# Another order of the setup: adjacency, degrees and edge list

### Which function is being tuned?

```python
# layer 0: A_hat from A + I and its degrees; two linear layers with batch norms over all 64 graphs
# layer 1:
deg = A.sum(0) + A.sum(1) - diagonal(A)
L = diag(deg) - A
L_norm = rsqrt(deg)[:, None] * L * rsqrt(deg)[None, :]
_, U = eigh(L_norm)                       # U is needed whole
out = U @ (relu(U.T @ x @ W1 + b1) @ W2 + b2)
# layer 2: attention over the edges (src, dst), softmax per source, with log(A[src, dst])
# layer 3: two graph convolutions and four small LSTMs
```

### What was edited?

The adjacency is loaded first, then the first 256 columns of the constants (both identities), then the rest of them. Ten small loads of bias rows (`v_rows`) go from the scalar engine's queue to the sync engine's, ahead of x. The degrees are computed before the edge list is waited for. `dst_1h`, `src_b` and the first copy of transposed weights move on the scalar engine from the setup into turn 0, and the edge matmuls move behind the steps' own ones. Four memsets go from VectorE to GpSimd. The semaphores of the two square roots are shared; their counts are the only thing that differs there.

```diff
@@ -403,8 +403,9 @@
         @block.sync
         def _(sp):
 
-            sp.dma_start(con[:, :], a["constants"]).then_inc(s["con_loaded"], 16)
-            sp.dma_start(adj_n[:, :], a["adj"]).then_inc(s["con_loaded"], 16)
+            sp.dma_start(adj_n[:, :], a["adj"]).then_inc(s["adj_loaded"], 16)
+            sp.dma_start(con[:, 0:E], a["constants"][:, 0:E]).then_inc(s["adj_loaded"], 16)
+            sp.dma_start(con[:, E:CCOLS], a["constants"][:, E:CCOLS]).then_inc(s["con_loaded"], 16)
             blocks = [(WB_W1, a["L0_gnn_W1"].rearrange("(k p) d -> p k d", p=P), 2),
                       (WB_W2, a["L0_gnn_W2"].rearrange("p (k d) -> p k d", k=2), 2),
                       (WB_LIN, a["L2_gnn_W_lin"].unsqueeze(1), 1), (WB_VAL, a["L2_gnn_W_val"].unsqueeze(1), 1),
...
@@ -413,6 +414,13 @@
                       (WB_HH, a["L3_gnn_Whh"].rearrange("s (g p) d -> p (s g) d", p=P), 16)]
             for at_, src, k in blocks[0:2]:
                 sp.dma_start(w_nat[:, at_:at_ + k, :], src).then_inc(s["w0_loaded"], 16)
+            rows_ = [(VR_B1, "L0_gnn_b1", 2), (VR_G1, "L0_gnn_g1", 2), (VR_BE1, "L0_gnn_be1", 2), (VR_B2, "L0_gnn_b2", 1),
+                     (VR_G2, "L0_gnn_g2", 1), (VR_BE2, "L0_gnn_be2", 1), (VR_L1B1, "L1_gnn_b1", 1)]
+            for r, name, k in rows_:
+                sp.dma_start(v_rows[r:r + k, :], a[name].rearrange("(k d) -> k d", k=k)).then_inc(s["v_loaded"], 16)
+            sp.dma_start(v_rows[VR_A:VR_A + 1, :], a["L2_gnn_a"].rearrange("(o h) d -> o (h d)", o=1)).then_inc(s["v_loaded"], 16)
+            sp.dma_start(v_rows[VR_BIH:VR_BIH + 16, :], a["L3_gnn_bih"].rearrange("s (g d) -> (s g) d", d=P)).then_inc(s["v_loaded"], 16)
+            sp.dma_start(v_rows[VR_BHH:VR_BHH + 16, :], a["L3_gnn_bhh"].rearrange("s (g d) -> (s g) d", d=P)).then_inc(s["v_loaded"], 16)
             for k in range(4):
                 n = B // 4
                 sp.dma_start(x[:, k * n:(k + 1) * n, :], a["x"][k * n:(k + 1) * n].rearrange("b n d -> n b d"))\
...
@@ -456,17 +464,17 @@
 
             def graph_matrices():
 
-                pe.wait_ge(s["con_loaded"], 32)
+                pe.wait_ge(s["adj_loaded"], 32)
                 pe.wait_ge(s["ones_set"], 1)
 
                 mm(bank[1][:, 0:1], adj_n[:, :], ones[:, 0:1], start=True, stop=True).then_inc(s["pe_cols"], 1)
                 pe.wait_ge(s["edge_cols"], 1)
                 tr(bank[6][:, 0:2 * EC], s_flt[:, :], con[0:2 * EC, 0:2 * EC]).then_inc(s["edge_cols"], 1)
-                weights_transposed(0, 4)
                 pe.wait_ge(s["deg_ready"], 1)
                 tr(bank[5][:, P:2 * P], rot2[:, :], ident).then_inc(s["scaled_turned"], 1)
                 pe.wait_ge(s["scaled2"], 1)
                 tr(bank[5][:, 0:P], lap[:, :], ident).then_inc(s["scaled_turned"], 1)
+                weights_transposed(0, 4)
                 pe.wait_ge(s["deg_ready"], 2)
                 tr(bank[2][:, 0:P], rot[:, :], ident)
                 tr(bank[2][0:1, P:2 * P], sc[:, 8:9], ident)
...
@@ -753,11 +761,10 @@
             def first_turn():
 
                 h0, h1, h2, h3 = steps_of(0)
-                edges_sources()
                 pe_rows(h0)
                 pe_again(h0)
+                edges_sources()
                 pe_w(0)
-                edges_targets()
                 pe_col(h1)
                 pe_shifted(h0)
                 pe_rank(h0)
...
@@ -766,6 +773,7 @@
                 kept_fast(2, 2)
                 pe_off(0)
                 pe_diagonals(0)
+                edges_targets()
                 edges_ends()
                 pe_rows(h1)
                 pe_again(h1)
...
@@ -1231,13 +1239,6 @@
                 act.dma_start(s_int[0:EC, :], a["L2_gnn_src"].rearrange("(c e) -> c e", c=EC)).then_inc(s["edges_loaded"], 16)
                 act.dma_start(s_int[EC:2 * EC, :], a["L2_gnn_dst"].rearrange("(c e) -> c e", c=EC)).then_inc(s["edges_loaded"], 16)
                 act.dma_start(e_int[:, :], a["L2_gnn_src"].partition_broadcast(P)).then_inc(s["edges_loaded"], 16)
-                rows_ = [(VR_B1, "L0_gnn_b1", 2), (VR_G1, "L0_gnn_g1", 2), (VR_BE1, "L0_gnn_be1", 2), (VR_B2, "L0_gnn_b2", 1),
-                         (VR_G2, "L0_gnn_g2", 1), (VR_BE2, "L0_gnn_be2", 1), (VR_L1B1, "L1_gnn_b1", 1)]
-                for r, name, k in rows_:
-                    act.dma_start(v_rows[r:r + k, :], a[name].rearrange("(k d) -> k d", k=k)).then_inc(s["v_loaded"], 16)
-                act.dma_start(v_rows[VR_A:VR_A + 1, :], a["L2_gnn_a"].rearrange("(o h) d -> o (h d)", o=1)).then_inc(s["v_loaded"], 16)
-                act.dma_start(v_rows[VR_BIH:VR_BIH + 16, :], a["L3_gnn_bih"].rearrange("s (g d) -> (s g) d", d=P)).then_inc(s["v_loaded"], 16)
-                act.dma_start(v_rows[VR_BHH:VR_BHH + 16, :], a["L3_gnn_bhh"].rearrange("s (g d) -> (s g) d", d=P)).then_inc(s["v_loaded"], 16)
 
             def weights_stored(g, k):
 
...
@@ -1291,7 +1292,9 @@
                 act.wait_ge(s["edge_cols"], 3)
                 edge_columns(0, src_1h)
                 edge_places()
-                edge_columns(1, dst_1h)
+
+            def edge_rows_hot():
+
                 for c in range(EC):
                     t = f(src_b[:, c, :], ones[:, :], ACT.Copy, scale=s_col[:, c:c + 1])
                 t.then_inc(s["edge_hot"], 1)
...
@@ -1495,11 +1498,16 @@
 
                 h0, h1, h2, h3 = steps_of(i)
                 act_row(h0)
+                if i == 0:
+                    edge_columns(1, dst_1h)
                 turn_ended(i - 1)
                 act_length(step_after(h0))
                 act_w(i)
                 act_copied(h0)
                 act_column(step_after(h0))
+                if i == 0:
+                    edge_rows_hot()
+                    weights_stored(0, 4)
                 hidden_saved(a_before(i, 1), 0)
                 act_off(i)
                 act_row(h1)
...
@@ -1761,7 +1769,6 @@
             table_for(ACT.Sqrt)
             degrees()
             edge_hots()
-            weights_stored(0, 4)
             eigenvectors()
             layer1()
             layer2()
...
@@ -1916,6 +1923,10 @@
                 pool_scaled(step_after(h3))
                 pool_kept(step_after(h3))
 
+            pool.memset(kept[:, :, :], 0.0)
+            pool.memset(reflectors[:, :, :, :], 0.0)
+            pool.memset(h_rows_sb[:, :, :], 0.0)
+            pool.memset(hv[:, :, :], 0.0).then_inc(s["rows_set"], 1)
             pool_lead(0)
             pool_scaled(0)
             pool_kept(0)
...
@@ -1976,29 +1987,28 @@
             def graph_matrices():
 
                 DEG, DG, DINV, DHAT, RS_, POS = [sc[:, k:k + 1] for k in (0, 1, 2, 3, 8, 4)]
-                dve.wait_ge(s["edges_loaded"], 48)
-                copy(s_flt[:, :], s_int[:, :]).then_inc(s["edge_cols"], 1)
-                dve.wait_ge(s["con_loaded"], 32)
+                dve.wait_ge(s["adj_loaded"], 32)
                 link(tt(tmp[:, 0:P], adj_n[:, :], ident, ALU.mult))
                 link(dve.tensor_reduce(DG, tmp[:, 0:P], AX.X, ALU.add))
                 link(dve.tensor_reduce(RS_, adj_n[:, :], AX.X, ALU.add))
                 dve.wait_ge(s["pe_cols"], 1)
-
                 link(stt(DEG, bank[1][:, 0:1], RS_, DG, ALU.add, ALU.subtract))
 
                 link(ts(DHAT, DEG, 1.0, None, ALU.add))
                 link(ts(POS, DEG, 0.0, None, ALU.is_gt))
-                ts(DINV, DEG, 1e-30, None, ALU.max).then_inc(s["deg_in"], 1)
-                dve.wait_ge(s["edge_cols"], 2)
-                link.mark(copy(s_col[:, :], bank[6][:, 0:2 * EC]))
-                link.mark(copy(sum_st[:, :], e_int[:, :]))
-                link.settle()
-                stt(rank[:, 0, :], s_col[:, 0:EC], -float(E), con[:, C_KEY:C_KEY + EC], ALU.mult, ALU.add).then_inc(s["edge_cols"], 1)
-                dve.wait_ge(s["deg_std"], 1)
+                ts(DINV, DEG, 1e-30, None, ALU.max).then_inc(s["root_in"], 1)
+                dve.wait_ge(s["edges_loaded"], 48)
+                copy(s_flt[:, :], s_int[:, :]).then_inc(s["edge_cols"], 1)
+                dve.wait_ge(s["root_out"], 1)
                 link(dve.reciprocal(sc[:, 2:4], sc[:, 2:4]))
                 link(tt(DINV, DINV, POS, ALU.mult))
                 link(stt(rot2[:, :], ident, DEG, adj_n[:, :], ALU.mult, ALU.subtract))
                 ts(rot2[:, :], rot2[:, :], DINV, None, ALU.mult).then_inc(s["deg_ready"], 1)
+                dve.wait_ge(s["con_loaded"], 16)
+                link.mark(copy(sum_st[:, :], e_int[:, :]))
+                dve.wait_ge(s["edge_cols"], 2)
+                link(copy(s_col[:, :], bank[6][:, 0:2 * EC]))
+                stt(rank[:, 0, :], s_col[:, 0:EC], -float(E), con[:, C_KEY:C_KEY + EC], ALU.mult, ALU.add).then_inc(s["edge_cols"], 1)
                 stt(sum_st[:, :], sum_st[:, :], float(E), iota, ALU.mult, ALU.add).then_inc(s["edge_cols"], 1)
                 link(tt(rot[:, :], adj_n[:, :], ident, ALU.add))
                 dve.wait_ge(s["scaled_turned"], 1)
...
@@ -2020,6 +2030,7 @@
```

(25 more changed lines are left out.)

### What did one profiled run look like?

The page is one execution under the profiler, slowest core; times in us unless marked ns, Lnnn a source line. Parts: engine busy times, 40 slices in busy tenths (PEclk is TensorE's granted clock), DMA queues, the critical chain, the costliest instruction groups (busy, mean ns, idle before and its releaser), DMA issues.

```text
span 448.0 us, 8854 instructions; the slowest of 8 cores (436.9 to 448.0 us)
## 1 busy us (share of the span) xinstructions
PE 398.3 (89%) x2274; PEld 308.9 (69%) x2274; DVE 320.5 (72%) x1411; ACT 283.1 (63%) x980; POOL 172.6 (39%) x634
## 2 busy tenths in 40 slices
PE   1798999989999899887799999999899989989994
PEld 1587777767777676665567666676777868857993
DVE  4776558988879896789468877878965755634555
ACT  1754457777767775674768778777454552476674
POOL 0254536667556665455244545545520000001110
PEclk9998569999989989895979999999999999999998
DMA  7981000000000000000000000000000000000001
GB/s 160 263 251 37 1 2 1 3 0 2 2 2 2 1 3 1 2 1 1 2 1 2 2 2 2 2 2 2 2 2 0 2 2 0 1 0 0 1 2 48
DMA packets 6915, 9.07 MB, mean 20 GB/s; under 512 B 672, under 2 KB 3664, under 8 KB 6864
## 3 DMA queue, kind: packets, MB, share of 16 engines
q1 hardware_dynamic: 6626, 8.35, 6.7%
q10 hardware_dynamic: 238, 0.16, 0.7%
HBM read 7.93 MB, written 0.52 MB: 19 GB/s over the span
## 4 chain that ended last, share of the span: by engine, by line
PE 65%; DVE 11%; ACT 8%; SPq 7%; issue 5%; POOL 2%; DMA 1%; DVEq 0%; ACTq 0%; POOLq 0%
PE bank L543 6%; PE bank L553 6%; PE bank L1178 5%; PE bank L533 4%; PE bank L670 4%; PE bank L701 3%; SPq L418 3%; PE bank L660 3%; PE bank L677 3%; PE bank L1186 3%; SPq L421 2%; PE bank L702 2%; PE bank L971 2%; PE bank L688 2%; PE bank L588 2%
## 5 line engine op out<-in xcount | busy, mean ns | idle before, releaser
L1934 POOL COPY hid_t<-feat_t 128x128 f32<-128x128 f32 (+1 forms) x10 | 4.3, 466 | 91.1 <-DVE feat_t L2573 91.1
L670 PE MATMUL bank<-a_sb,pair 128*128 128x161 f32 (+62 forms) x126 | 30.2, 324 | 9.4 <-ACT a_sb L1467 9.3
L543 PE MATMUL bank<-at,w_t 128*128 128x512 f32 x64 | 36.8, 658 | 0.0
L1796 POOL TENSOR_TENSOR hv<-reflectors,hv 1x1 f32<-1x1 f32 x63 | 11.3, 180 | 59.7 <-DVE hv L2238 52.6
L1454 ACT ACTIVATE pair<-bank,con 128x1 f32<-128x1 f32 x63 | 21.9, 348 | 19.2 <-PE bank L660 18.8
L660 PEld LDWEIGHTS bank<-hv,reflectors 1*128 1x128 f32 x124 | 19.2, 193 | 20.6 <-DVE reflectors L2208 9.6
L670 PEld LDWEIGHTS bank<-a_sb,pair 128*128 128x128 f32 x126 | 22.0, 212 | 14.4 <-ACT pair L1454 10.9
L1730 ACT ACTIVATE hid_t<-bank,gate_b 128x128 f32<-128x128 f32 (+3 forms) x72 | 26.2, 424 | 6.9 <-PE bank L1186 4.0
L701 PE MATMUL bank<-h_rows_sb 1*128 1x127 f32 (+62 forms) x126 | 28.3, 305 | 0.7 <-DVE h_rows_sb L2215 0.2
L660 PE MATMUL bank<-hv,reflectors 1*128 1x1 f32 x124 | 24.0, 260 | 4.6 <-DVE reflectors L2208 4.6
L677 PE MATMUL bank<-a_sb,con 128*128 128x161 f32 (+62 forms) x126 | 26.9, 298 | 0.7 <-ACT xs L1464 0.7
(11 more groups left out here) (413 smaller groups left out, 1239.9 us busy)
## 6 DMA issues: line engine op xcount, KB each, us to landing
out<-x SPq DMA_DIRECT2D x2, 256.0 KB, 2.3
con<-in_constants SPq DMA_DIRECT2D x1, 483.5 KB, 3.9
w_nat<-in_L_gnn_W SPq DMA_DIRECT2D x2, 128.0 KB, 7.4
e_int<-in_L_gnn_src ACTq DMA_DIRECT2D x1, 128.0 KB
l_w<-in_L_gnn_W SPq DMA_DIRECT2D x2, 64.0 KB
wg<-in_L_gnn_Wg SPq DMA_DIRECT2D x2, 64.0 KB
adj_n<-in_adj SPq DMA_DIRECT2D x1, 64.0 KB, 4.5
x<-in_x SPq DMA_DIRECT2D x4, 0.5 KB, 12.0
```

The costliest lines, as they stand in the source:

```text
L543: mm(l0_mid[k][:, :], w_t[:, WB_W1 + k, :], at[n % 2][:, :, :], start=True, stop=True).then_inc(s["l0_hid"], 1)
L670: mm(bank[5][:, k:n], pair[:, h:h + 2 * P - 1:2], a_sb[:, k:n], start=True, stop=True).then_inc(s["h_rows"], 1)
```

### What were the times without the change?

| what | us |
|---|---|
| median of 3 runs | 449.73 |
| lowest and highest run | 447.98, 463.64 |
| the profiled execution: its time, by the span of its slowest core | 448.0 |
| spans of the 8 cores | 436.9 to 448.0 |

### What did the forecast say?

The reduction's serial steps, not setup alone, were taken to bound the kernel. 449.7 us, minus 0 for setup, plus 1 for the queue gave 450.7, less a little for a luckier clock: 450.5 us predicted, range 445.5 to 455.

### Faster or slower?

Slower: a run takes 1.5% more time than it did.

The changed kernel takes 454.19 us (median of 4 runs, 449.23 to 455.31), the kernel before on the same chip 448.86 us. The ratio is 1.0146, with a 95% interval of 1.009 to 1.0203: slower by one and a half per cent. Medians are over all executions; the ratios leave out the disturbed ones (the cores of one of the chip's two dies over 1% slower than those of the other, or the whole over 1.5% above the kernel's fastest), and the counts of core spans further down leave out only those whose dies differ. The profiled execution took 454.58 us, its slowest core 452.8.

A forecast was written before the change was run, and what follows sets the result against it.

The forecast's parts named there:

- where the gain ends: At step 4 the reflector's slot waits for its store, issued behind all loads; a gain in front of it buys nothing.
- 1 to 3 of the 4.1 us of issues: Sync engine's queue: eleven added issues ahead of x, 0.37 us each; 1 to 3 us of their 4.1 us show.
- 449.7 - 0 + 1: Whole kernel: 449.7 us before, no gain from the setup, 1 us for the longer queue; 450.7 us at the low end.
- the way to slower: Step 4: all 4.1 us show, TensorE pauses longer and stays at low clock, 5.5 us more; 459 us.
- the gain that was to reach the fifth row: Setup to step 4: first length 3 us earlier, half of the 2.4 us moved shows in turn 0, 1.5 to 2 left.

### Why was the prediction right in part on the place and wrong on the size?

The forecast was 450.5 us with no change as the likeliest case; measured are 454.19 us and a ratio of 1.0146, clearly slower.

**The main cause is the sync engine's queue.** The change puts ten bias-row loads and one more piece of the constants ahead of x in it. The store of the first reflector row is issued in the same queue behind all loads, and the fifth reflector row can't be written before it has landed, as it goes into the same slot. With the stores of the first four rows issued between the weight loads, and all else as changed, the kernel took 445.72 us instead of 454.19, ratio 0.9991 (0.9943 to 1.0039). With the ten loads back on the scalar engine's queue it took 448.67 us, ratio 1.0029 (0.9979 to 1.0078). Early stores in the kernel before won nothing that can be told: 447.56 us, ratio 0.9965 (0.9911 to 1.0019).

**Right in part: where the gain ends.** The prediction said that the setup's gain would be eaten by the wait for that store. So it was on the slowest core: the wait rose from 1.2 to 5.1 us, while the core was 4.1 us ahead one row earlier. On the other seven cores the gain was already gone at the third row, ahead of any store, as told below. The prediction also said that 1 to 3 of the 4.1 us of issues would show in the queue: x is issued 4.8 us later on the mean of the cores, the first store 2.0 us later. That range was right with some luck. Its reason was that the DMA moves little from 5 to 8 us, and this was so on the slowest core before, at 58 GB/s, and on two others, but five cores moved 233 to 294 GB/s then.

The Trainium skill, page "DMA: Bandwidth & Descriptors", section "Anatomy of one DMA — SWDGE (gpsimd) path", says that the DMA engines don't wait on semaphores and that a wait is held on the issuing sequencer ahead of dispatch. The trace agrees: in the changed kernel every core issues its first store only behind its last load, at 32 to 37.5 us, while with the early stores the same row is stored from 17.5 to 22.3 us on.

**Wrong: the step from the wait to the total, "449.7 - 0 + 1".** The sum was the time before, nothing for the setup's gain and 1 us for the longer queue. It took the low end of its own 1 to 3 us, where the store came 2.0 us later, and it took a delay at one row for a delay of the kernel. The mean span of the cores rose by 2.6 us (441.2 to 443.8 over all compared runs), and early stores brought it back to 441.0. But the time goes by the slowest core, and that rose by 5.4 us on the mean (446.0 to 451.4).

What a long wait costs on its own core is shown. On the six cores, of all 64 profiled, that waited longest for the store (3.5 to 5.8 us) TensorE falls to the low clock, for 6.8 us or more, between 1.7 us before and 0.2 us after the fifth row's write. Each takes 5.2 us from there to the sixth row's, where a core at full clock takes 3.6. The prediction had named this, a longer pause with a lower clock behind it at 459 us, but only as the way to slower and outside the sum.

How the slowest core loses the rest isn't shown. In the three kernels with the late queue (the changed one, the one with its old turn 0, the one with four extra matmuls) 25 of 128 core spans are over 448 us; in the kernel before it is 6 of 272, and in the three kernels with early stores 2 of 232. Most of that is the mean delay: with 3.2 us added to each, 43 of the 272 spans before would be over 448. Over 451.5 us they would be 6 of 272, but 10 of the 128 are. Two cores of the changed kernel:

```profile
core 1: 452.8 us, clock 0.929
...
core 3: 438.0 us, clock 0.965
```

The first of these two waited 5.1 us at the fifth row, had TensorE busy 5.72 us of the 10 around it, at 0.69 of full clock, and was at half clock for the whole stretch from 50 to 60 us. The second waited for nothing. But the wait doesn't fix the outcome of a single core. In the kernel with the extra matmuls a core with 4.9 us of wait ended at 441.2 us. The slowest core before had only 1.2 us of wait and the same 17 us of low clock behind it, and so had a core of the kernel with early stores that waited for nothing and ended at 443.4 us. And of the 4.8 us between the slowest cores before and after only 1.6 are there at the 49th row, at 256.7 us.

**Wrong: the gain that was to reach the fifth row.** The prediction let the first length start 3 us earlier, took half of the 2.4 us of work moved into turn 0 off that, and had 1.5 to 2 us left at the fifth row. The first length came 4.9 us earlier on the slowest core, more than thought: the ten bias-row issues had also held up the scalar engine's table load (at 9.12 us before, 1.98 after) and the square root behind it, and with them back on the scalar engine the second row comes 1.4 us later. Without any wait for the store the changed kernel reaches the fifth row at 35.4 us on the mean, 0.7 ahead of before, although its second row is written 3.2 us earlier. The edge matmuls now stand right ahead of the third row's matmul. Of one execution, TensorE on a core that was fast by then, and on one that wasn't:

```profile
16.87 0.39 PE L602 MATMUL bank<-av,lap 128*128 128x128 f32 x2
...
18.82 0.39 PE L607 MATMUL bank<-wv,av 128*128 128x128 f32 x2
...
19.63 1.14 PE L495 MATMUL bank<-dst_1h,perm 128*128 128x128 f32 x8
...
21.47 0.43 PE L678 MATMUL bank<-a_sb,pair 128*128 128x160 f32 x2
```

```profile
17.09 0.63 PE L602 MATMUL bank<-av,lap 128*128 128x128 f32 x2
...
20.67 0.63 PE L607 MATMUL bank<-wv,av 128*128 128x128 f32 x2
...
22.23 2.05 PE L495 MATMUL bank<-dst_1h,perm 128*128 128x128 f32 x8
...
25.61 0.43 PE L678 MATMUL bank<-a_sb,pair 128*128 128x160 f32 x2
```

The same pair of 128 x 128 matmuls takes 0.39 us on one core and 0.63 on the other, and the row's matmul starts at 21.47 or at 25.61 us. From the second row's write to the third's the changed kernel takes 7.0 us where the full clock came 1.3 us behind the second row, and 9.8 to 11.3 us where it came 7 us or more behind. The kernel before took 6.0 us with the full clock 1.4 us behind, and 5.4 to 5.5 where it came together with the row. So at the same moment of the clock the new order costs 1.0 us, and a late clock up to 4.3 more. The kernel before isn't free of that: its one core with a late clock, at 30.4 us, took 9.5.

The Trainium skill, page "TensorE: Matmul & The Clock Gate", section "Part 1: The HAM clock gate", says that the engine starts throttled, at 1.2 of 2.4 GHz, and that activity releases it. The durations go that way: the eight edge matmuls took 2.05 us at the low level and 1.14 at the high one.

The setup's gain brought the first rows forward but not the clock. The full clock came at 21.3 us before and at 23.4 after, on the mean, so that its distance from the second row grew from 1.8 to 7.3 us. What the change did to that moment isn't settled: it came at 21.6 us with early stores, where TensorE's work up to then is the same, and at 25.0 with the old turn 0. Eight cores of one execution scatter more than that.

### What carries over to other kernels?

A queue that carries loads and also small stores on which the main chain waits is on the critical path as soon as the chain gets faster. Ask what is issued behind the loads before adding to them, and issue the first stores between them.

A gain ahead of a fixed gate is lost, and worse than lost: it becomes idle time of TensorE, and behind the longest waits here (3.5 to 5.8 us) the clock was down and the next row took 5.2 us instead of 3.6. A gain in front of the rise of TensorE's clock can be lost too: rows that come earlier run at the low level. With a metric that takes the slowest of eight cores, look at the mean span and at the slowest one: here the first rose by 2.6 us and the second by 5.4.

### What did the runs show of the hardware?

The granted clock's column reads 1.00 up to 30 us on every core, also where the matmuls run at the low level (0.63 against 0.39 us for the same pair). The records begin only with the first release, at 16.4 to 30.4 us over the 64 cores profiled; ahead of it durations have to be read, not the column.

The release came between 16.8 and 27.0 us on the eight cores of one execution, with the same program and setups that ended within 1.3 us of each other.

A later start of x by 4.8 us cost the queue's end only 2.0 us. While x waited, the DMA carried the constants, the first weights and the bias rows: by 8 us it had moved a mean of 0.87 MB per core, against 1.19 before, and by 20 us 3.85 MB against 4.52. At the mean 262 GB/s that it moved from 20 to 32 us, the 0.67 MB between them are an estimated 2.5 us. By the clock records a core spent between 32 and 73 us of its span at the low level, in kernels whose medians differ by under 2%.
